# Second pass of layer 1's attention begun after 16 maxima units, with the maxima sent out in halves and the expert indices turned two tiles sooner

### What is the reference?

```python
def layer0(x):
    xn = layernorm(x)
    s = softmax(q @ k.T * scale) @ v @ w_out + b_out
    logits = xf @ Wr.T
    vals, idx = top_k(logits.T, cap)          # 48 experts, cap = 64 tokens each
    w = softmax(vals)
    h = gelu(einsum('ecd,esdm->ecsm', xf[idx], W1) + b1)
    y = einsum('ecsm,esmk->ecsk', h, W2) + b2
    ffn = zeros.at[idx].add(y * w)
    return x + s * silu(ffn)
def layer1(x):
    xn = layernorm(x)
    attn = softmax(where(causal, einsum('bqhd,bkhd->bhqk', q, k) * scale, -inf))
    s = einsum('bhqk,bkhd->bqhd', attn, v) @ Wo + bo
    eid = argmax(xn @ centroids.T)            # one of 8 experts per token
    ffn = xn + alpha * expert[eid](layernorm(xn))
    return x + s * silu(ffn)
```

### Which lines change?

Group 0's units are sorted so that the 8 units of two heads, which are the first half of the queries, come first. Their maxima are split, transposed and sent out alone, the other half after unit 23. The second pass begins after 16 units instead of 29, takes four units a step until it is level with the old schedule at step 8, and asks for the second half of the maxima at step 4 only. The sort's stages move with the units, and GpSimd's 16 indirect writes of the sort go into steps 4 to 7, four a step, instead of two ahead of the loop and two a step. The second stack is loaded ahead of layer 1's expert weights, the third behind the two bounces. In layer 0 the indices are transposed at tile 8, the weights still at tile 10. The expert's layer norm scales without its bias. Not shown: the copies of maxima in the new layout, and the semaphore counts that follow from it.

```diff
-    SLOT_STEP = 10
+    UNITS0 = sorted(UNITS, key=lambda v: -v[1])
+    HALF0 = sum(1 for v in UNITS0 if v[1] == 2)
+    LEAD = 2
+    INDEX_STEP = 8
+    WEIGHT_STEP = 10
...
-        return min(NG * NU, NU + 5 + 3 * n, AHEAD + 2 * n)
+        return min(NG * NU, 2 * HALF0 + 4 * n, AHEAD + 2 * n)
...
-            def store_m(g):
-                sp.wait_ge(sm["s_mte"], g + 1)
-                sp.dma_start(m_scr[g], mrows[:, :]).then_inc(sm["s_mscr"], 16)
-                sp.wait_ge(sm["s_mscr"], 16 * (g + 1))
-                sp.dma_start(stack(0, g)[KQ:KM, :, :].rearrange("p j t -> p (j t)"),
-                             m_scr[g].rearrange("(a n) q -> a (n q)", a=3)).then_inc(sm["s_mrow"], 16)
+            def store_m(g, hs):
+                sp.wait_ge(sm["s_mte"], m_count(g, hs[0]) + 1)
+                sp.dma_start(m_scr[g, hs[0]:hs[-1] + 1].rearrange("h r q -> r h q"), mrows[:, hs[0]:hs[-1] + 1, :]).then_inc(sm["s_mscr"], 16)
+                sp.wait_ge(sm["s_mscr"], 16 * (m_count(g, hs[0]) + 1))
+                for h in hs:
+                    sp.dma_start(stack(0, g)[KQ:KM, :, 512 * h:512 * h + 512],
+                                 m_scr[g, h].rearrange("(a j t) q -> a j (t q)", a=3, j=GH)).then_inc(sm["s_mrow"], 16)
 
...
             store_parts(0)
             load_stack(0)
+            load_stack(1)
             load_experts()
             store_parts(1)
-            load_stack(1)
+            store_m(0, [0])
+            store_m(0, [1])
             load_stack(2)
-            store_m(0)
...
-                for t in range(2 * n + 2, 2 * n + 4) if 2 * n + 2 < NT else ():
+                for t in range(4 * n - 16, 4 * n - 12) if 4 <= n < 4 + NT // 4 else ():
...
+                if i == INDEX_STEP:
+
+                    pe.wait_ge(sm["s_cc"], 2)
+                if i == WEIGHT_STEP:
 
                     pe.wait_ge(sm["s_cc"], 4)
...
-            def turn_slots():
-
-                pe.wait_ge(sm["s_sl"], 7)
-                pe.wait_ge(sm["s_fin"], SLOT_STEP - 1)
-                nc.tensor.transpose(pM[:, 256:256 + E0], slots[:, 0:2, :].rearrange("e a c -> e (a c)"), ident[0:E0, 0:E0])
-                nc.tensor.transpose(pM[:, 304:304 + E0], slots[:, 2:4, :].rearrange("e a c -> e (a c)"),
+            def turn_slots(k):
+
+                pe.wait_ge(sm["s_sl"], (6, 7)[k])
+                pe.wait_ge(sm["s_fin"], (INDEX_STEP, WEIGHT_STEP)[k] - 1)
+                nc.tensor.transpose(pM[:, 256:256 + E0], slots[:, (2, 0)[k]:(4, 2)[k], :].rearrange("e a c -> e (a c)"),
                                     ident[0:E0, 0:E0]).then_inc(sm["s_ctr"], 1)
 
...
-            def turn_m(g):
-                pe.wait_ge(sm["s_msp"], 5 * g + 5)
-                nc.tensor.transpose(pH[:, :].bitcast(bf16)[0:3 * GH * BT, 0:P],
-                                    mparts[:, :, :, :].rearrange("p a j t -> p (a j t)"), identb[:, :]).then_inc(sm["s_mt"], 1)
+            def turn_m(g, hs):
+                pe.wait_ge(sm["s_msp"], 5 * m_count(g, hs[0]) + 5)
+                if g == 0 and hs[0] == 0:
+                    pe.wait_ge(sm["s_v1e"], NC)
+                if g == 0 and hs[0]:
+                    pe.wait_ge(sm["s_mte"], 1)
+                for h in hs:
+                    last = nc.tensor.transpose(pH[:, :].bitcast(bf16)[0:3 * GH * BT // 2, P * h:P * h + P],
+                                               mparts[:, h, :, :, :].rearrange("p a j t -> p (a j t)"), identb[:, :])
+                last.then_inc(sm["s_mt"], 1)
...
-                    pe.wait_ge(sm["s_mrow"], 16 * (g + 1))
+                    pe.wait_ge(sm["s_mrow"], 16 * (2 * g + (2 if g else 1)))
+                if n == 4 and j == 0:
+                    pe.wait_ge(sm["s_mrow"], 32)
...
+                if u == HALF0 - 1 + LEAD:
+                    turn_m(0, [0])
+                if u == NU - 1 + LEAD:
+                    turn_m(0, [1])
+
+            for u in range(units_before(0)):
+                unit_and_rest(u)
...
-                if i == SLOT_STEP - 3:
+                if i == INDEX_STEP - 1:
                     merge()
-                if i == SLOT_STEP - 1:
+                if i == INDEX_STEP:
+                    columns(0)
+                if i == WEIGHT_STEP - 1:
                     weights()
-                if i == SLOT_STEP:
-                    columns()
...
+                if g == 0 and u == HALF0 - 1:
+                    split_m(0, [0])
                 if u % NU == NU - 1:
-                    split_m(g)
-
-            def split_m(g):
-                dve.wait_ge(sm["s_um"], NU * (g + 1))
+                    split_m(g, halves(g)[-1])
+
+            def split_m(g, hs):
+                k = m_count(g, hs[0])
+                dve.wait_ge(sm["s_um"], NU * g + (HALF0 if k == 0 else NU))
+                if k:
+                    dve.wait_ge(sm["s_mt"], k)
+                t4 = slice(4 * hs[0], 4 * hs[-1] + 4)
...
+                if u == HALF0 - 1 + LEAD:
+                    rows_m(0, [0])
+                if u == NU - 1 + LEAD:
+                    rows_m(0, [1])
+                if u < 2 * NU:
+                    sort_stage(u - AFF0 - 11)
```

More of the change, by code:

```diff
@@ L87, in build @@
         k_scr = nc.dram_tensor("k_scr", [B, 3, NG // B, DH, GH * S], bf16, kind="Internal").ap()
-        m_scr = nc.dram_tensor("m_scr", [NG, 3 * GH * BT, P], bf16, kind="Internal").ap()
+        m_scr = nc.dram_tensor("m_scr", [NG, 2, 3 * GH * BT // 2, P], bf16, kind="Internal").ap()
         ones_rows = nc.dram_tensor("ones_rows", [3, GH * S], bf16, kind="Internal").ap()
@@ L200, in build @@
         negr = sb("negr", [P, GH, BT])
-        mparts = sb("mparts", [P, 3, GH, BT], bf16)
-        mrows = sb("mrows", [3 * GH * BT, P], bf16)
+        mparts = sb("mparts", [P, 2, 3, GH, BT // 2], bf16)
+        mrows = sb("mrows", [3 * GH * BT // 2, 2, P], bf16)
         rden = sb("rden", [P, 4, GH])
@@ L299, in sel_count, with units_of, halves, m_count @@
             return sum(1 for m in range(n + 1) if STEPS[m % NSTEP][2] == STEPS[m % NSTEP][1] * P)
+        def units_of(u):
+            return (UNITS if u // NU else UNITS0)[u % NU]
+        def halves(g):
+            return [[0], [1]] if g == 0 else [[0, 1]]
+        def m_count(g, h):
+            return h if g == 0 else g + 1
         def ends(n):
@@ L460, in _ @@
                 if (n + 4) % NSTEP == 0 and g < NG:
-                    store_m(g)
+                    store_m(g, [0, 1])
                 if n % NSTEP == 0 and n // NSTEP + 2 < NG and n:
@@ L547, in _ @@
             build_v(1)
-            pool.wait_ge(sm["s_te"], 7)
-            pool.wait_ge(sm["s_xn"], 3 * NT)
-            pool.wait_ge(sm["s_xs0"], 48)
             def sort_tile(t):
+                if t == 0:
+                    pool.wait_ge(sm["s_te"], 7)
+                    pool.wait_ge(sm["s_xn"], 3 * NT)
+                    pool.wait_ge(sm["s_xs0"], 48)
                 pool.indirect_dma_start(out=xs_rows, out_offset=bass.IndirectOffsetOnAxis(ap=pos[:, t:t + 1], axis=0),
                                         in_=s_sb[:, t, :], in_offset=None).then_inc(sm["s_pos"], 16)
-            for t in range(2):
-                sort_tile(t)
             for n in range(NG * NSTEP + 2):
@@ L697, in _ @@
                     values(i - 1)
-                if i == SLOT_STEP:
-                    turn_slots()
+                if i == INDEX_STEP:
+                    turn_slots(0)
+                if i == WEIGHT_STEP:
+                    turn_slots(1)
                 turn(i)
@@ L846, in unit @@
                 g = u // NU
-                j, heads, qt = UNITS[u % NU]
+                j, heads, qt = units_of(u)
                 if u % NU == 0:
@@ L939, in turn_heads @@
                     pe.wait_ge(sm["s_fce"], NSORT)
-                    pe.wait_ge(sm["s_mte"], NG)
+                    pe.wait_ge(sm["s_mte"], NG + 1)
                 for t in range(4):
@@ L950, in project1, with unit_and_rest @@
                 last.then_inc(sm["s_pj1"], 1)
-            for u in range(NU):
+            def unit_and_rest(u):
                 unit(u)
@@ L962, in _ @@
                     count_earlier()
-            turn_m(0)
-            for u in range(NU, units_before(0)):
-                unit(u)
+                if u == HALF0 - 1 + LEAD:
[4 more added lines that the diff above has]
+                unit_and_rest(u)
             pe.wait_ge(sm["s_rkc"], 1)
@@ L985, in _ @@
                         wait_ffn(pe, ffn_count(n))
-                    turn_m((n + 4) // NSTEP)
+                    turn_m((n + 4) // NSTEP, [0, 1])
                 if not last_step:
@@ L992, in _ @@
                 if sub >= 0:
-                    pe.wait_ge(sm["s_mte"], min(NG, 1 + (n + 4) // NSTEP))
+                    pe.wait_ge(sm["s_mte"], min(NG, 1 + (n + 4) // NSTEP) + 1)
                     ffn(j, sub)
@@ L1219, in weights, with columns @@
                                         slot_s[:, 2:3], None, ALU.mult).then_inc(sm["s_sl"], 1)
-            def columns():
```

(76 more changed lines are left out.)

### What does the profiler show before the change?

How to read it: one execution, slowest core, us unless ns; L and a number is a source line. 1 busy time by engine, 2 the same in 40 slices (tenths; PEclk the granted TensorE clock), 3 DMA queues, 4 the chain that set the end, 5 groups by cost and what they waited for, 6 DMA issues and landing times. The chain is left out here.

```text
span 594.7 us, 10215 instructions
## 1 busy us (share of the span) xinstructions
PE 499.9 (84%) x3574; PEld 275.9 (46%) x3574; DVE 403.1 (68%) x876; ACT 315.2 (53%) x624; POOL 145.7 (24%) x174
## 2 busy tenths in 40 slices
PE   3978899899960166877999999999999999999783
PEld 2646577544430032632335555555455555554332
DVE  7579935265640877899678778777787787774135
ACT  2433544465540273450576656766666667666673
POOL 2000005654773000011652021021110110211772
PEclk9989999999995586755799999999999999999996
DMA  4994199598335727940013002021030030000112
GB/s 125 251 144 39 51 283 287 142 272 197 34 29 112 192 107 218 309 139 9 32 53 95 9 23 91 14 61 57 13 96 15 18 95 15 13 10 9 28 41 76
DMA packets 100839, 56.57 MB, mean 95 GB/s; under 512 B 30314, under 2 KB 96132, under 8 KB 99588
## 3 DMA queue, kind: packets, MB, share of 16 engines
q1 hardware_dynamic: 95540, 50.67, 33.8%
q0 software_dynamic: 5248, 5.25, 5.3%
HBM read 40.58 MB, written 15.29 MB: 94 GB/s over the span
## 5 line engine op out<-in xcount | busy, mean ns | idle before, releaser
L1682 ACT ACTIVATE qk_mem<-pT 128x512 f32<-128x512 f32 (+3 forms) x320 | 147.7, 493 | 111.3 <-PE pT L887 105.8
L1380 DVE TENSOR_REDUCE negm<-pS 128x1 f32<-128x640 f32 (+3 forms) x128 | 128.7, 1019 | 13.7 <-PE pS L865 12.3
L862 PE MATMUL pS<-w1r 72*128 72x512 bf16 (+3 forms) x384 | 107.0, 355 | 4.3 <-DVE negm L1380 3.2
L887 PE MATMUL pT<-w1r 75*128 75x512 bf16 (+3 forms) x320 | 102.4, 336 | 1.9 <-ACT qk_mem L1682 0.3
L566 POOL TENSOR_SCALAR_AFFINE_SELECT qk_mem<-qk_mem 128x512 f32<-128x512 f32 x64 | 42.6, 666 | 217.3 <-ACT qk_mem L1682 191.8
L902 PE MATMUL pM<-qk_mem,xnT 128*32 128x512 f32 (+3 forms) x768 | 82.7, 502 | 5.9 <-ACT qk_mem L1682 2.5
L1376 DVE TENSOR_REDUCE negm<-pS 128x2 f32<-128x256 f32 (+1 forms) x64 | 52.3, 817 | 10.5 <-PE pS L865 10.4
L865 PE MATMUL pS<-causal,identb 128*128 128x128 bf16 x256 | 57.3, 233 | 0.0
L862 PEld LDWEIGHTS pS<-w1r 72*128 72x128 bf16 x384 | 37.7, 105 | 23.9 <-DVE negm L1380 8.9
L887 PEld LDWEIGHTS pT<-w1r 75*128 75x128 bf16 x320 | 32.4, 103 | 34.4 <-ACT qk_mem L1682 23.1
L515 POOL DMA_INDIRECT mem<-xn_rows,g_idx x24 | 23.2, 968 | 100.0 <-DVE s_idx L1230 86.7
(11 more groups left out here) (282 smaller groups left out, 793.9 us busy)
## 6 DMA issues: line engine op xcount, KB each, us to landing
w1r<-in_L_ffn_W_dram SPq DMA_DIRECT2D x24, 512.0 KB, 6.2
w1r<-q_scr SPq DMA_DIRECT2D x24, 192.0 KB
w1r<-k_scr SPq DMA_DIRECT2D x24, 192.0 KB
acc_rows<-mem SPq DMA_DIRECT2D x4, 1024.0 KB, 9.4
w1r<-acc_rows SPq DMA_DIRECT2D x16, 256.0 KB, 4.8
w2s<-in_L_ffn_W_dram SPq DMA_DIRECT2D x4, 768.0 KB, 12.9
mem<-in_L_ffn_w_dram SPq DMA_DIRECT2D x1, 2048.0 KB, 11.7
mem<-in_L_ffn_w_dram SPq DMA_DIRECT2D x8, 256.0 KB, 6.3
```

Source lines behind the costliest of these rows:

```text
L862: last = nc.tensor.matmul(pS[:, u % 2, at:at + w], stack(0, g)[0:KQ, h, qt * P:qt * P + P], stack(1, g)[0:KQ, h, k0:k0 + w], start=True, s ...
L887: nc.tensor.matmul(bank, stack(1, g)[0:KM, j, kt * P:kt * P + P], stack(0, g)[0:KM, j, q0:q0 + cols], start=True, stop=True).then_inc(sm[" ...
L1380: nc.vector.tensor_reduce(negm[:, j, qt:qt + 1], pS[:, u % 2, 0:keys], AX.X, ALU.max, negate=True).then_inc(sm["s_um"], 1)
L1682: nc.scalar.activation(pr1[:, n % 2, j, 0:cols], pT[:, j % 2, 0:cols], ACT.Exp, scale=SC1).then_inc(sm["s_e1"], 1)
```

### What were the times without the change?

| what | before |
|---|---|
| time, median of 3 runs | 600.25 us (592.07 to 602.46) |
| the profiled execution's own time | 596.49 us |
| its span | 594.7 us |
| TensorE matmuls busy | 499.9 us (84%) |
| VectorE busy | 403.1 us (68%) |
| ScalarE busy | 315.2 us (53%) |
| GpSimd busy | 145.7 us (24%) |
| mean granted TensorE clock | 0.91 |

### Faster or slower?

Slower: a run takes 1.1% more time than it did.

| what | before | after |
|---|---|---|
| time, median of 20 runs | 599.78 us (590.42 to 603.1) | 601.67 us (594.56 to 606.51) |
| ratio | 1 | 1.011 (95% interval 1.0074 to 1.0146) |
| the profiled execution's own time | 596.49 us | 595.78 us |
| its span | 594.7 us | 594.0 us |
| matmuls busy, mean granted clock | 499.9 us, 0.91 | 504.1 us, 0.907 |

The account below looks back on a forecast made before the run. The prediction took layer 0's end to be bound by the scatter chain, layer 1's stretch by VectorE, and step 8 onward by TensorE. Gains of 2.5 + 5 = 7.5 us from 600.25 gave about 592 us, range 583 to 600.

Parts of the forecast that it names:

- Indices turned sooner let the scatters begin 4.2 us sooner, 2.5 us of it kept.: End of layer 0: gathers begin some 9 us sooner, the first scatter up to 4.2 us sooner; 2.5 us gained.
- The second pass begins 16 us sooner.: Layer 1: with 16 units the second pass begins about 16 us before 278.51; omitted units and sort stages return in steps 0-7.
- VectorE bounds this stretch; TensorE fills up in the first steps until the clock rises; five of VectorE's 9.2 idle us come back.: Layer 1, 262 to 307 us: VectorE busy 35.81 of 45, at most 9.2 us recoverable; four units a step fill TensorE.
- The 5 us themselves.: Layer 1's predicted gain: 5 us kept of the 9.2 us of VectorE's idle time from 262 to 307 us.
- From step 8 on nothing is gained or lost.: Layer 1's second pass from step 8: old order, bounded by TensorE, gain 0.
- The counter-case: Layer 1: GpSimd's writes in steps 4-7 delay step 8's masking, bounces queue behind expert weights; about 602 us, no separate chance.

### Why was the prediction wrong?

The forecast was a gain of 7.5 us (600.25 - 7.5 = 592.75, given as 592 us); measured were 601.67 us, a ratio of 1.011 to the kernel before, outside the range of 583 to 600. The measure used below, the layer 1 stretch, runs from the issue of layer 0's last scatter to the first masking of step 8 of the second pass. The main cause: **layer 1's new order moves the first steps of the second pass, 0 to 8, into a time in which TensorE runs at half clock, and the stretch is 6.2 us longer with it, 131.1 us against 124.9.** With layer 1's new order alone and layer 0 as it was, the stretch was 131.3 us and the ratio to the kernel before 1.0095. With idle matmuls added to the changed kernel, the mean clock from the first score of the second pass to the masking of step 8 was 0.91 instead of 0.66, and the stretch fell to 124.7 us, that of the old order, although TensorE had more to do; the ratio was 1.0008 (0.9937 to 1.008). Of these 6.4 us, 4.5 lie in the steps, and 1.9 ahead of them, where the maxima came back from DRAM sooner.

Five traces of the new order bear the clock out. From the first score of the second pass to the masking of step 8 they took 45.6 us at a mean clock of 0.91 and 45.5 at 0.88 (both with the idle matmuls), 50.0 at 0.66 (the changed kernel), 51.1 at 0.62 (layer 1's part alone), and 56.5 at 0.55 (with the expert weights loaded behind the first maxima).

- *Indices turned sooner let the scatters begin 4.2 us sooner, 2.5 us of it kept.* Right in mechanism and nearly in size. The first scatter waited for the first result and no longer for the gathers, and went from 128.56 to 122.89 us. The last one stood at 184.13, 179.56 and 178.35 us in three traces with the old indices, and at 176.82, 180.83, 176.68, 175.83 and 177.87 in five with the new: 180.7 against 177.6 on average, 3.1 us, with ranges that overlap. Little of the gain is lost on the way: the chain of scatters took 53.2 to 55.6 us with either. Whether the kernel's time follows is not settled. With the index columns turned sooner alone it took 594.11 us, a ratio of 0.9882 (0.9808 to 0.9957), but these four runs average 594.4 us, and the eight quickest of the kernel before beside them 594.6.
- *The second pass begins 16 us sooner.* Nearly right: it began 20.6 us sooner in the trace, 13.3 us if both are counted from the last scatter (81.06 against 94.38 us).
- *VectorE bounds this stretch; TensorE fills up in the first steps until the clock rises; five of VectorE's 9.2 idle us come back.* This is the step that failed. The row from 262 to 307 us of the kernel before shows TensorE busier than VectorE, 39.40 against 35.81 of 45 us, at a mean clock of 0.70; the forecast counted VectorE's idle time and gave what TensorE needs at half clock no price. It took the rise of the clock for granted within a few steps, as before the change, when the clock rose 10.5 us into the second pass. In the trace after, the clock is 0.84 in one stretch of 5 us (270 to 275) and 0.50 again for the next 20. Steps 0 to 8, which now hold 13 more units and the sort stages, take 50.2 us instead of 30.7: 19.5 us more, where a start 16 us sooner and a gain of 5 allow 11. So the 13.3 us of the earlier start are gone and 6.2 more. TensorE is busy for 45.27 of the 50 us from 258 to 308 at a mean clock of 0.66. With the idle matmuls, it was 41.64 of 46 at 0.91, although it had more to do.
- *The 5 us themselves.* No trace shows them. With the idle matmuls the stretch took 124.7 us, with these and the expert weights behind the first maxima 125.3, against 124.9 in the old order. But both carry 58 idle matmuls in these steps, recorded with 0.38 us a pair at the full clock, and begin at half clock, so what the new order takes at the full clock without them was not measured. VectorE was busy for 37.90 of the 46 us from 256 to 302 in the trace with the idle matmuls; the steps wait for the reductions of four units, and these for the scores, so the idle time is spread in small pieces. That last reading is argued from the rows and was not tried.
- *From step 8 on nothing is gained or lost.* Right within 2 us: from the first score of step 9 to the end it is 594.0 - 308.12 = 285.9 us, and 594.7 - 309.26 = 285.4 before, but 593.0 - 305.83 = 287.2 with the index columns alone, where these steps are the old ones.
- *The counter-case, GpSimd's 16 writes hold back the masking at step 8, and the bounces (the maxima's way through DRAM) queue behind the expert weights.* The writes did not: the last was issued at 300.22 us, and GpSimd then idled 6.73 us for ScalarE until the masking at 307.91. The bounce did queue (rows ready at 246.65 us, store issued at 251.02), and TensorE waited 3.12 us for it. What this wait costs stays open. With the expert weights loaded behind the first maxima it was gone, and the kernel took 599.23 us, a ratio of 1.0014 (0.9957 to 1.0071); but in that trace the clock was lower and the stretch 135.0 us. It is not the main cost: with layer 1's part alone the wait was 1.87 us, and the stretch no shorter (131.3 us).

TensorE does not idle long in these steps. It stops for pieces under a microsecond, as at 273.70 us, where it had waited 0.91 us for a reduction shortly before the clock fell back (two matmuls of the same shape take 0.55 us there and 1.06 us at 275.62):

```profile
272.39 0.23 PE L882 MATMUL pS<-w1r 72*128 72x128 bf16 x1 [0.19 <-DVE negm L1415]
...
273.70 0.55 PE L882 MATMUL pS<-w1r 72*128 72x512 bf16 x2 [0.91 <-DVE negm L1415]
...
275.62 1.06 PE L882 MATMUL pS<-w1r 72*128 72x512 bf16 x2
```

The Trainium skill, in "TensorE: Matmul & The Clock Gate", section "A second HAM failure mode: psum-queue depth-cycling", describes a kernel in which TensorE idles shortly and often between groups of matmuls and its clock goes up and down. This case's trace agrees, with 0.50, 0.84 and 0.50 in neighbouring stretches; which of the idle pieces, if any, brought the clock down is not shown.

What stays open is the size. The 6.2 us lost in layer 1 less the 3.1 gained in layer 0 are 3.1 us; the ratio of 1.011 stands for about 6.5, the medians for 1.9. How much of the difference between runs of one kernel is the clock's doing was not measured either. A run of the changed kernel of 594.56 us had a mean granted clock of 0.92, one of 602.89 us had 0.897, which is in line with it, but the two were not compared by their traces. The one trace of a long run of the new order, 601.73 us with the expert weights behind the first maxima, points the same way: clock at half almost up to 310 us, a stretch of 135.0 us.

### What carries over to other kernels?

A busy TensorE is not a fast one: before matmul-heavy work is moved ahead into a stretch that another engine paces, read the granted clock of that stretch, and price the moved work at that clock for as long as the stretch lasts. Split a change that acts in two places and time the parts: here one part lets layer 1 start about 3 us sooner, and the other costs 6.2 us. If TensorE is nearly full at half clock, a run with idle matmuls added can show whether the clock is the cost, but only if the granted clock under the steps in question rose in it: in one order here it did, and the stretch fell by 6.4 us, in the other it did not, and the stretch grew by 4.2.

### What did the runs show of the hardware?

- With 66 idle matmuls added to the changed kernel, 58 of them in steps 0 to 8 of the second pass, these steps took 45.8 us instead of 50.2, at a mean clock of 0.91 instead of 0.66. The same number added to the old order lengthened the layer 1 stretch from 124.9 to 129.2 us.
- TensorE was busy for 18.57 of the 20 us from 275 to 295 (4.43 + 4.77 + 5.00 + 4.37) in the changed kernel, and the granted clock was 0.50 throughout.
- The same code of layer 0 ends at different times: the last scatter was issued at 178.35 to 184.13 us in three traces with the old indices, and at 175.83 to 180.83 in five with the new, two of which, on one chip, have 176.68 and 180.83.
